# A four-stage gated block on one core: attention values and router logits from column groups, sums inverted between two block transposes, FP4 steps of the large weights on GpSimd

## The chip, the core and the metric

The kernel runs on one core of a Trainium2 chip. Its five engines are TensorE (PE in the profile; its weight loads are PEld), VectorE (DVE), ScalarE (ACT), GpSimd (POOL) and SyncE (SP), each with an instruction stream of its own; they meet through semaphores only. Transfers run on DMA queues that an engine starts. The metric is the device time of one launch in microseconds (us), the median of several runs.

## The reference

The input x has 2 x 512 tokens of 128 values, the context 2 x 32 tokens of 96 values. Four sublayers follow each other, each after a layer norm and with a gated residual:

```python
x = x + tanh(g_xattn[0]) * L0_xattn(layernorm(x), ctx)   # 16 heads of 8, 32 keys, then relu FFN 128-256-128
x = x + tanh(g_ffn[0])   * L0_ffn(layernorm(x))          # router: best of 8 experts 128-512-128, times its probability
x = x + tanh(g_xattn[1]) * L1_xattn(layernorm(x), ctx)   # ternary weights, int8 activations, two attentions, FFN
x = x + tanh(g_ffn[1])   * L1_ffn(layernorm(x))          # gated FFN 128-352-128, weights and activations in FP4

def L0_xattn(x, y):
    q, k, v = heads(x @ Wq + bq), heads(y @ Wk + bk), heads(y @ Wv + bv)
    out = merge(softmax(q @ k.T / sqrt(8)) @ v)
    return relu(out @ W1 + b1) @ W2 + b2

def L0_ffn(x):
    logits = x @ w_gate + b_gate
    ...

def bitnet_linear(x, W, b):
    i_scale = max(max(abs(x)), 1e-8) / 127               # of the whole tensor
    qx = clip(round(x / i_scale), -128, 127)
    ...

def fp4_quant_dequant(x):                                # blocks of 16 along the last dimension
    scale = max(max(abs(xb)) / 6, 1e-12)
    q = grid[searchsorted(mid, abs(xb / scale))] * sign(xb) * scale
```

## The kernel before

The kernel is one program of about 1,900 lines with five functions, one for each engine. The order on an engine is the written one, no scheduler stands between; where an engine needs something of another it waits on a semaphore (`wait_ge`), and what produces it counts that semaphore up (`then_inc`). `link` and `mark` order VectorE's own steps.

The 1,024 tokens are eight tiles (T) of 128; HT = 4 tiles make one half b, a batch element. The four sublayers run one after the other over all tokens; the change lies in the first, in the router of the second, and in preparations that run beside them. GpSimd's `rstd` (L322) serves each layer norm.

**Attention.** The 16 heads are four chunks (NC) of four heads (HC); a chunk's 4 x 32 exponentials fill 128 rows. In step i of the loop over `range(T + 4)` TensorE computes the scores of tile i (L711, 512 columns), transposes the exponentials of tile i-2 chunk by chunk (L725), multiplies those of tile i-3 by the values (L735: the chunk of `exT` is the stationary operand, `vx` moves with 36 columns, 32 of values and 4 of a mask that gives the sums of four heads) and turns the normalised result of tile i-4 over (L743). ScalarE copies the scores from PSUM (L401), takes the exponential (L434) and evacuates the transposed exponentials. VectorE takes the maximum of a tile (L1194), GpSimd subtracts it (L333). VectorE inverts the sums (`rd`, L1209) and multiplies (`oN`, L1210). After the loop ScalarE copies the turned result `oT` from PSUM, TensorE runs the four hidden matmuls (L753) and the second layer (L762), and VectorE updates the residual `xs` half by half (L1257) with the statistics of the next norm behind each half. An earlier update adds the bias b2 over all tiles (L1198, in loop step 4). `keep_clock` (L664) and `start_clock` (L681) are matmuls whose results nobody reads.

**FP4 weights.** The last sublayer's three weights lie in `pf`, 128 x 1120. Inside the attention loop VectorE takes the maxima of their blocks (`wam`, L1176, steps 5 and 6), the scales and their inverses (`wsl`, `wup`, L1184, `winv`, L1218, step 7) and the product `wv` (L1221, step 8). ScalarE takes its scaled absolute value `wab`; behind the loop VectorE takes the maximum of that with a constant (L1224; `wab` is named xgT in the trace, whose memory it uses), adds and subtracts it (L1226, L1227, which rounds) and multiplies by the scales (`wq4`, L1228, named wq in the order). TensorE transposes the nine pieces of `wq4` (L769, L779). Behind these steps on VectorE stand the scale of the context (L1232 to L1234), its codes `c` (L1252) and `cq` (L1249), and then the first residual update.

**Norm, router, routing.** After the second `rstd` VectorE (L1148) and ScalarE normalise the tiles, TensorE transposes them, and the router (L791) multiplies each tile by the gate weights (`wg`, 8 columns). VectorE converts four ternary weights (`ternary(range(4))`, L1275 and L1279, sign and code of each), then adds the bias to the logits (L1285) and takes their maximum and the one-hot choice. With that TensorE counts the routing (L800).

## Time and profile before

| what | before |
|---|---|
| median of 3 runs | 169.65 us (169.61 to 169.76) |
| the profiled execution | 170.84 us |
| its span | 168.9 us |
| granted TensorE clock, mean | 1.0 of full speed |
| TensorE busy | 156.7 us (93%) |
| VectorE busy | 127.8 us (76%) |
| ScalarE busy | 84.7 us (50%) |
| GpSimd busy | 63.6 us (38%) |
| chain that ended last | TensorE 56%, VectorE 24%, ScalarE 5%, GpSimd 5%, DMA 3%, issue 5% |

The span runs from the first to the last instruction that the profiler recorded; the time of the execution also holds what lies around it. Busy shares are means over all four sublayers, and TensorE's hold the matmuls whose results nobody reads, so they don't tell what a stage waits for. The chain that ended last is followed back from the last instruction, at each step to what released it.

### The profile page before, as it was taken

What the parts mean: (1) busy time and instruction counts of PE and PEld (TensorE: products, weight loads), DVE (VectorE), ACT (ScalarE), POOL (GpSimd) and SP (SyncE); (2) the same over time, 40 slices, a digit from 0 to 9 for tenths busy, and PEclk for the clock granted to TensorE, in tenths of its full rate; (3) what the DMA queues carried; (4) which work ended last, traced back from release to release, by engine and by line L of the source; (5) the groups of instructions that cost most, each with busy time, mean ns of one, the idle gap of its engine ahead of it and who ended that gap; (6) DMA issues with size and microseconds to landing.
All of it is one profiled execution on the core that took longest, in us unless ns stands there. A gap on an engine that the chain in (4) does not pass through costs nothing.

```text
span 168.9 us, 3331 instructions
## 1 busy us (share of the span) xinstructions
PE 156.7 (93%) x1044; PEld 110.2 (65%) x1044; DVE 127.8 (76%) x449; ACT 84.7 (50%) x214; POOL 63.6 (38%) x71
## 2 busy tenths in 40 slices
PE   7999999999999999999999899899989968789993
PEld 5874577858674989999999734564424435256663
DVE  0486477987987857899564398766898999999971
ACT  3015958758573743333331046232299625878641
POOL 1222564200400477777774022000000235799730
PEclk9999999999999999999999999999999999999999
DMA  5999900000030587777811400000000000000112
GB/s 160 360 367 344 271 8 0 4 4 0 0 124 0 147 265 214 217 200 192 240 54 50 124 0 2 0 4 0 0 2 0 4 0 0 2 0 0 31 31 62
DMA packets 8656, 14.71 MB, mean 87 GB/s; under 512 B 944, under 2 KB 4144, under 8 KB 8512
## 3 DMA queue, kind: packets, MB, share of 16 engines
q1 hardware_dynamic: 7696, 12.45, 24.0%
q0 software_dynamic: 800, 1.64, 3.2%
q10 hardware_dynamic: 144, 0.43, 0.9%
q8 instruction: 8, 0.13, 0.3%
q14 instruction: 8, 0.07, 0.1%
HBM read 12.15 MB, written 2.36 MB: 86 GB/s over the span
## 4 chain that ended last, share of the span: by engine, by line
PE 56%; DVE 24%; issue 5%; ACT 5%; POOL 5%; DMA 3%; DVEq 0%; POOLq 0%; ACTq 0%
PE psum L853 7%; PE psum L664 5%; PE psum L866 5%; PE psum L681 5%; PE psum L735 4%; PE psum L1058 3%; PE psum L711 3%; DVE hmax L1557 2%; POOL y_tokens L352 2%; PE psum L837 2%; PE psum L762 2%; PE psum L753 2%; PE psum L725 2%; DMA h1T<-y_tokens 2%; DVE st L1125 2%
## 5 line engine op out<-in xcount | busy, mean ns | idle before, releaser
L664 PE MATMUL psum<-ph 128*128 128x512 f16 x152 | 38.9, 379 | 0.7 <-DVE xs L1463 0.3
L322 POOL TENSOR_TENSOR rs<-ve,mhalf 128x4 f32<-128x4 f32 x8 | 8.3, 1034 | 63.7 <-DVE ve L1132 32.5
L664 PEld LDWEIGHTS psum<-ph 128*128 128x128 f16 x152 | 14.4, 100 | 14.1 <-issue 1.0
L339 POOL DMA_INDIRECT xg<-x_tokens,idx x13 | 13.6, 1049 | 14.2 <-DVE idx L1329 10.5
L853 PE MATMUL psum<-xgT,w1t 128*128 128x128 f32 x120 | 16.2, 279 | 0.4 <-issue 0.4
L866 PE MATMUL psum<-w,hT 128*128 x120 | 16.0, 277 | 0.0
L853 PEld LDWEIGHTS psum<-xgT,w1t 128*128 128x128 f32 x120 | 14.6, 192 | 0.8 <-issue 0.7
L866 PEld LDWEIGHTS psum<-w,hT 128*128 128x128 f32 x120 | 14.6, 192 | 0.2
L352 POOL DMA_INDIRECT y_tokens<-xg,tok_of x12 | 13.0, 1081 | 3.7 <-issue 3.4
L1359 DVE TENSOR_SCALAR hT<-psum,w1t 128x128 f32<-128x128 f32 x30 | 9.1, 345 | 6.2 <-PE psum L853 6.1
L401 ACT ACTIVATE xgT<-psum 128x128 f32<-128x128 f32 x15 | 4.2, 278 | 18.1 <-PE psum L845 14.8
L333 POOL TENSOR_TENSOR sd<-h1T,mx 128x512 f32<-128x512 f32 x8 | 9.3, 1171 | 9.5 <-DVE mx L1194 9.5
L1125 DVE BATCH_NORM_STATS2 st<-xs 128x6 f32<-128x128 f32 x32 | 7.1, 280 | 5.3 <-DMA xs<-in_x 5.1
L681 PE MATMUL psum<-blank 128*128 128x256 f16 x56 | 9.5, 341 | 1.0 <-POOL blank L317 1.0
L509 ACT ACTIVATE hT<-psum,w1t 128x128 f32<-128x128 f32 x30 | 9.3, 366 | 1.6 <-PE psum L853 1.6
L1194 DVE TENSOR_REDUCE mx<-h1T 128x16 f32<-128x512 f32 x8 | 5.5, 685 | 5.9 <-ACT h1T L401 5.9
L681 PEld LDWEIGHTS psum<-blank 128*128 128x128 f16 x56 | 6.6, 122 | 3.5 <-POOL blank L317 1.0
L711 PE MATMUL psum<-kbd,qT 128*128 128x512 f32 x16 | 8.2, 605 | 0.1
L735 PE MATMUL psum<-vx,exT 128*128 128x36 f32 x64 | 8.1, 273 | 0.0
L735 PEld LDWEIGHTS psum<-vx,exT 128*128 128x128 f32 x64 | 7.8, 192 | 0.2
L1034 PE MATMUL psum<-wgT,h1T 128*128 128x352 f32 x16 | 6.1, 483 | 1.9 <-ACT h1T L564 1.7
L464 ACT ACTIVATE xn<-xs,negm 128x128 f32<-128x128 f32 x6 | 2.0, 392 | 11.6 <-DVE negm L1142 11.6
(303 smaller groups left out, 356.8 us busy)
## 6 DMA issues: line engine op xcount, KB each, us to landing
w1t<-in_moe_w1x SPq DMA_DIRECT2D x15, 322.0 KB
pl<-in_pk_l SPq DMA_DIRECT2D x1, 1284.5 KB, 10.1
pf<-in_pk_f SPq DMA_DIRECT2D x1, 560.0 KB, 11.0
xs<-in_x SPq DMA_DIRECT2D x2, 256.0 KB, 4.7
y_tokens<-blank SPq DMA_DIRECT2D x1, 512.0 KB, 12.1
x_tokens<-xn SPq DMA_DIRECT2D x2, 256.0 KB, 2.0
h1T<-y_tokens SPq DMA_DIRECT2D x2, 256.0 KB, 3.4
pa<-in_pk_a ACTq DMA_DIRECT2D x1, 420.0 KB, 3.6
```

Source lines behind the costliest of these rows:

```text
L333: nc.gpsimd.tensor_tensor(sd[:, k], scores[:, k], spread(mx[:, k, :], M), ALU.subtract).then_inc(s["s_shifted"], 1)
L339: nc.gpsimd.indirect_dma_start(out=xg[:, t, :], out_offset=None, in_=x_tokens, in_offset=bass.IndirectOffsetOnAxis(ap=idx[:, t:t + 1], axi ...
L352: nc.gpsimd.indirect_dma_start(out=y_tokens, out_offset=bass.IndirectOffsetOnAxis(ap=tok_of[:, t:t + 1], axis=0), in_=xg[:, t, :], in_offs ...
L509: nc.scalar.activation(hT[:, t % 2, c, :], bank[t % 2][:, c * P:(c + 1) * P], ACT.Relu, bias=w1t[:, t, HID + D + c:HID + D + c + 1]).then_ ...
L664: nc.tensor.matmul(bank[k][:].rearrange("p (a b) -> p a b", b=P), HF("ones"), HF("ones").unsqueeze(1).broadcast_to([P, 4, P]), start=True, ...
L681: nc.tensor.matmul(bank[7][:, 0:2 * D], zeros[:, 0:P], zeros, start=True, stop=True)
L711: nc.tensor.matmul(bank[i % 2][:], tok(qT, i), kbd[:, i // HT].rearrange("p h m -> p (h m)"), start=True, stop=True).then_inc(s["s_psum"], 1)
L735: mm = nc.tensor.matmul(bank[4 + t % 2][:, c * VW:(c + 1) * VW], tok(exT[:, t % 2], c), vx[:, t // HT, c, :], start=True, stop=True)
L853: mm = nc.tensor.matmul(out[:, c * P:(c + 1) * P], w1t[:, t, c * P:(c + 1) * P], xgT[:, t, :], start=True, stop=True)
L866: mm = nc.tensor.matmul(bank[2 + t % 2][:, 0:D], hT[:, t % 2, c, :], w2[:, bass.ds(e, 1), c, :].rearrange("p a d -> p (a d)"), start=(c == ...
L1125: v.bn_stats(st[:, t, :], xs[:, t, :]).then_inc(s["bn_done"], 1)
L1359: v.tensor_scalar(hT[:, t % 2, c, :], bank[4 + t % 2][:, c * P:(c + 1) * P], w1t[:, t, HID + D + c:HID + D + c + 1], 0.0, ALU.add, ALU.max ...
```

## The change

**Values.** The values are computed for a pair of tiles (PAIR = 2) at a time, and with the operands exchanged: the values (or the mask) of a chunk are stationary, 32 columns wide, and the transposed exponentials of both tiles move, 256 columns in f32. Chunk c writes PSUM partitions 32c to 32c+31. `exp_sums` does this with the mask, which gives each head's sum on eight rows, `exp_values` with the values. The result thus stands with the model dimension on partitions already: TensorE's transposes L743, VectorE's `oN` and ScalarE's copies of `oT` are gone. VectorE transposes the sums in blocks of 32 x 32, inverts them at 32 columns, transposes the inverse back and multiplies once per pair. `exT` has four buffers instead of two.

**FP4 weights.** The product, the addition, the subtraction and the last product go to GpSimd; the maximum stays on VectorE. The maxima and scales of the weights stand one loop step earlier, and so does the update by b2.

**Router.** The gate weights are padded to 32 columns with zeros and are stationary in four column groups; the bias comes first, by four matmuls of one row each. VectorE transposes the logits in blocks instead of adding the bias. The nine transposes of `wq4` stand behind the router, in the place of eight matmuls of `keep_clock`.

**Else.** One ternary conversion stays ahead of the logits, three go behind the first embedding of the context; the transfer of `pf` is issued ahead of that of `pl`.

```diff
-VW = HC * DH + HC
+VW = HC * DH
+PAIR = 2
...
+            sp.dma_start(pf[:], pk_f).then_inc(d_f, 16)
             sp.dma_start(pl[:], pk_l).then_inc(d_l, 16)
-            sp.dma_start(pf[:], pk_f).then_inc(d_f, 16)
...
                 nc.gpsimd.tensor_tensor(sd[:, k], scores[:, k], spread(mx[:, k, :], M), ALU.subtract).then_inc(s["s_shifted"], 1)
+            pool.wait_ge(d_f, 16)
+            pool.wait_ge(s["w4_scales"], 1)
+            nc.gpsimd.tensor_tensor(blocks(wv[:]), blocks(pf[:]), spread(winv[:], BLK), ALU.mult).then_inc(s["w4_over"], 1)
+            pool.wait_ge(s["w4_abs"], 2)
+            pool.wait_ge(s["w4_over"], 1)
+            nc.gpsimd.tensor_tensor(wtr[:], wv[:], wab[:], ALU.add).then_inc(s["w4_over"], 1)
+            pool.wait_ge(s["w4_over"], 2)
+            nc.gpsimd.tensor_tensor(wtr[:], wtr[:], wab[:], ALU.subtract).then_inc(s["w4_over"], 1)
             for b in range(B):
                 rstd(1, b)
+            pool.wait_ge(s["w4_over"], 3)
+            nc.gpsimd.tensor_tensor(blocks(wq4[:]), blocks(wtr[:]), spread(wsl[:], BLK), ALU.mult).then_inc(s["w4_ready"], 1)
...
+            def by_chunk(p, k, stationary):
+
+                for c in range(NC):
+                    mm = nc.tensor.matmul(bank[k + p % 2][c * VW:(c + 1) * VW, 0:PAIR * P], stationary(c),
+                                          exT[:, p % 2 * PAIR:(p % 2 + 1) * PAIR, c * P:(c + 1) * P], start=True, stop=True)
+                return mm
+
+            def exp_sums(p):
+                pe.wait_ge(s["exT_ready"], PAIR * (p + 1))
...
+                by_chunk(p, 4, lambda c: C("vmask")).then_inc(s["sum_psum"], 1)
+
+            def exp_values(p):
+                by_chunk(p, 6, lambda c: vx[:, p * PAIR // HT, c, :]).then_inc(s["o_psum"], 1)
...
-                        mm = nc.tensor.matmul(bank[4 + t % 2][:, c * VW:(c + 1) * VW], tok(exT[:, t % 2], c), vx[:, t // HT, c, :],
-                                              start=True, stop=True)
-                    mm.then_inc(s["o_psum"], 1)
...
+                if i == T + 2:
+                    pe.wait_ge(d_a2, 16)
+                    hidden(0, 0)
+                if i >= 4 and i % PAIR == 0:
+                    exp_sums(i // PAIR - 2)
+                if i >= 5 and i % PAIR == 1:
+                    exp_values((i - 1) // PAIR - 2)
+            exp_values(T // PAIR - 1)
+            hidden(0, 1)
+            keep_clock(2, 2)
+            hidden(1, 0)
+            hidden(1, 1)
...
+                    link(v.transpose(sums_T[:], bank[4 + p % 2][:, 0:PAIR * P]))
+                    sums = sums_T[:].rearrange("p (b j d) -> p b j d", j=HC, d=DH)
+                    link(v.reciprocal(inverse[:], sums[:, :, :, 0]))
+                    divisor_done = mark(v.transpose(rd[:, p % 2], inverse[:].unsqueeze(3).broadcast_to([P, PAIR * HT, HC, DH])))
...
+                    v.tensor_tensor(oT[:, p * PAIR * P:(p + 1) * PAIR * P], bank[6 + p % 2][:, 0:PAIR * P], rd[:, p % 2],
+                                    ALU.mult).then_inc(s["oT_ready"], 1)
...
             dve.wait_ge(s["w4_abs"], 1)
-            link(v.tensor_scalar(wab[:], wab[:], 1.25 * 2.0 ** 22, None, ALU.max))
-            dve.wait_ge(s["w4_over"], 1)
-            link(v.tensor_tensor(wtr[:], wv[:], wab[:], ALU.add))
-            link(v.tensor_tensor(wtr[:], wtr[:], wab[:], ALU.subtract))
-            v.tensor_tensor(blocks(wq4[:]), blocks(wtr[:]), spread(wsl[:], BLK), ALU.mult).then_inc(s["w4_ready"], 1)
+            v.tensor_scalar(wab[:], wab[:], 1.25 * 2.0 ** 22, None, ALU.max).then_inc(s["w4_abs"], 1)
...
+                for g in range(P // M):
+                    at = slice(g * M, (g + 1) * M)
+                    mm = nc.tensor.matmul(bank[0][at, b * P:(b + 1) * P], pa[:, PK_A["wg"].start:PK_A["wg"].start + M],
+                                          half(xnT, b).rearrange("p (t n) -> p t n", n=P)[:, :, at], start=False, stop=b == B - 1)
...
-            ternary(range(4))
+            ternary(range(1))
             dve.wait_ge(s["logits_psum"], 1)
-            link(v.tensor_tensor(lg[:], bank[0][:, 0:T * E].rearrange("p (t e) -> p t e", e=E),
-                                 A("bg").unsqueeze(1).broadcast_to([P, T, E]), ALU.add))
...
+            link(v.transpose(lg[:].rearrange("p t m -> p (t m)"), bank[0][:, 0:T * M]))
...
             embed(0, visT, "b_d2v")
+            ternary(range(1, 4))
```

The order below is GpSimd's from the first sublayer's norm to the second stage, first of the kernel before. `rs` is the rstd of a layer norm, `sd` the shifted scores, `xg` the first gathered expert tile.

```order
L322 TENSOR_TENSOR rs<-ve,mhalf 128x4 x2
L333 TENSOR_TENSOR sd<-h1T,mx 128x512 x8
L322 TENSOR_TENSOR rs<-ve,mhalf 128x4 x2
L339 DMA xg<-x_tokens,idx 128x128 x9
L352 DMA y_tokens<-xg,tok_of 2944x128
```

And of the changed kernel; `wv`, `wtr` and `wq` are the FP4 steps, `xgT` is the memory of `wab`.

```order
L324 TENSOR_TENSOR rs<-ve,mhalf 128x4 x2
L335 TENSOR_TENSOR sd<-h1T,mx 128x512 x8
L338 TENSOR_TENSOR wv<-pf,winv 128x1120
L341 TENSOR_TENSOR wtr<-wv,xgT 128x1120
L343 TENSOR_TENSOR wtr<-wtr,xgT 128x1120
L324 TENSOR_TENSOR rs<-ve,mhalf 128x4 x2
L347 TENSOR_TENSOR wq<-wtr,wsl 128x1120
L351 DMA xg<-x_tokens,idx 128x128 x9
```

Three of the four steps now stand between the last subtraction and the second norm's two rstd, the fourth behind them and ahead of the gathers.

VectorE's order from its last work on the attention to the first residual update, before; `gm`, `isc` and `inv` are the scale of the context.

```order
L1209 RECIPROCAL rd<-psum 128x16
L1210 TENSOR_TENSOR oN<-psum,rd 128x128
L1224 TENSOR_SCALAR xgT<-xgT 128x1120
L1226 TENSOR_TENSOR wtr<-wv,xgT 128x1120
L1227 TENSOR_TENSOR wtr<-wtr,xgT 128x1120
L1228 TENSOR_TENSOR wq<-wtr,wsl 128x1120
L1232 TENSOR_REDUCE gm<-psum 128x1
L1233 TENSOR_SCALAR isc<-gm 128x1
L1234 RECIPROCAL inv<-isc 128x1
L1252 TENSOR_SCALAR c<-pa,inv 96x64
L1249 TENSOR_SCALAR cq<-c 96x64
L1257 SCALAR_TENSOR_TENSOR xs<-psum,tg,xs 128x512
```

The same stretch of the changed kernel, where the attention ends with the pair's inversion and product.

```order
L1233 RECIPROCAL inverse<-sums_T 128x32
L1234 STREAM_TRANSPOSE rd<-inverse 128x256
L1239 TENSOR_TENSOR oT<-psum,rd 128x256
L1253 TENSOR_SCALAR xgT<-xgT 128x1120
L1257 TENSOR_REDUCE gm<-psum 128x1
L1258 TENSOR_SCALAR isc<-gm 128x1
L1259 RECIPROCAL inv<-isc 128x1
L1277 TENSOR_SCALAR c<-pa,inv 96x64
L1274 TENSOR_SCALAR cq<-c 96x64
L1282 SCALAR_TENSOR_TENSOR xs<-psum,tg,xs 128x512
```

Between the maximum on `wab` and the scale of the context stood three passes over 1,120 columns; now nothing stands there, and the context's codes come next.

TensorE's order from the transposes of the normalised tiles to the routing, before (`ph` are matmuls of `keep_clock`, apart from L800).

```order
L648 MATMUL psum<-pc,xn 128x128 x4
L664 MATMUL psum<-ph 128x512
L648 MATMUL psum<-pc,xn 128x128 x4
L664 MATMUL psum<-ph 128x512
L791 MATMUL psum<-pa,xnT 128x8 x8
L664 MATMUL psum<-ph 128x512 x8
L800 MATMUL psum<-ph,oh 8x1 x8
```

And of the changed kernel (the routing, L828, follows three more matmuls of `keep_clock` behind these rows).

```order
L792 MATMUL psum<-pc,pa 32x256 x4
L656 MATMUL psum<-pc,xn 128x128 x4
L672 MATMUL psum<-ph 128x512
L656 MATMUL psum<-pc,xn 128x128 x4
L672 MATMUL psum<-ph 128x512
L799 MATMUL psum<-xnT,pa 32x128 x8
L814 MATMUL psum<-pc,wq 128x128 x2
L814 MATMUL psum<-pc,wq 96x128
L819 MATMUL psum<-pc,wq 128x128 x2
L819 MATMUL psum<-pc,wq 128x96
L819 MATMUL psum<-pc,wq 128x128 x2
L819 MATMUL psum<-pc,wq 128x96
```

The router's matmuls have 32 columns of weights and 128 that move, the bias (L792) stands ahead of the transposes, and the nine pieces of `wq4` stand where eight matmuls of `keep_clock` were.

## Rows read from the trace of the kernel before

**Rows 1.** Chain that ended last, in order of time: start us, us, what.

```profile
26.11 0.44 PE psum L725 x4
26.55 0.82 PE psum L735 x8
...
27.50 0.86 PE psum L711 x2
...
35.74 3.43 PE psum L753 x8
```

**Rows 2.** Timeline of the attention loop: start, us, engine, line, out<-in, [idle before <-releaser].

```profile
20.05 0.69 DVE L1194 TENSOR_REDUCE mx<-h1T 128x16 f32<-128x512 f32 x1 [1.38 <-ACT h1T L401]
...
22.88 1.28 DVE L1198 SCALAR_TENSOR_TENSOR xs<-pa,tg,xs 128x1024 f32<-128x1024 f32 x1
23.04 2.02 POOL L333 TENSOR_TENSOR sd<-h1T,mx 128x512 f32<-128x512 f32 x1 [1.17 <-DVE mx L1194]
...
25.15 0.72 DVE L1176 TENSOR_REDUCE wam<-pf 128x35 f32<-128x560 f32 x1
...
29.03 0.69 DVE L1194 TENSOR_REDUCE mx<-h1T 128x16 f32<-128x512 f32 x1 [0.43 <-ACT h1T L401]
...
29.80 1.05 POOL L333 TENSOR_TENSOR sd<-h1T,mx 128x512 f32<-128x512 f32 x1 [1.20 <-DVE mx L1194]
...
30.16 0.74 DVE L1184 TENSOR_SCALAR wsl<-wam 128x70 f32<-128x70 f32 x1
30.82 0.18 DVE L1184 TENSOR_SCALAR wup<-wam 128x70 f32<-128x70 f32 x1
30.88 0.63 ACT L434 ACTIVATE ex<-sd 128x512 f32<-128x512 f32 x1 [0.88 <-POOL sd L333]
31.04 0.59 DVE L1218 RECIPROCAL winv<-wup 128x70 f32<-128x70 f32 x1
```

**Rows 3.** Timeline, VectorE from the FP4 steps to the first residual update.

```profile
34.63 0.73 DVE L1224 TENSOR_SCALAR xgT<-xgT 128x1120 f32<-128x1120 f32 x1
35.40 1.32 DVE L1226 TENSOR_TENSOR wtr<-wv,xgT 128x1120 f32<-128x1120 f32 x1
...
40.03 0.25 DVE L1252 TENSOR_SCALAR c<-pa,inv 96x64 f16<-96x64 f32 x1
...
41.18 0.75 DVE L1257 SCALAR_TENSOR_TENSOR xs<-psum,tg,xs 128x512 f32<-128x512 f32 x1 [0.69 <-PE psum L762]
```

**Rows 4.** Timeline from the second norm over router and routing to the first experts.

```profile
45.34 1.85 DVE L1148 TENSOR_SCALAR xn<-xs,mv,rs 128x128 f32<-128x128 f32 x6
45.45 1.11 POOL L322 TENSOR_TENSOR rs<-ve,mhalf 128x4 f32<-128x4 f32 x1 [1.03 <-DVE ve L1132]
...
49.99 0.23 DVE L1285 TENSOR_TENSOR lg<-psum,pa 128x64 f32<-128x64 f32 x1 [0.28 <-PE psum L791]
...
51.65 0.34 PE L800 MATMUL psum<-ph,oh 128*8 128x1 f16 x8
...
60.67 0.61 DVE L1359 TENSOR_SCALAR hT<-psum,w1t 128x128 f32<-128x128 f32 x2 [1.59 <-PE psum L853]
```

**Rows 5.** Timeline, GpSimd and VectorE in the last sublayer.

```profile
138.50 0.72 POOL L367 TENSOR_TENSOR oT<-oN,qT 128x256 f32<-128x256 f32 x1 [1.07 <-ACT qT L573]
139.30 0.73 POOL L369 TENSOR_TENSOR oT<-oT,qT 128x256 f32<-128x256 f32 x1
...
139.46 0.59 DVE L1599 TENSOR_SCALAR negm<-mv 128x4 f32<-128x4 f32 x1
```

**Rows 6.** Timeline, TensorE: 32-row groups in the third sublayer, the full array in the second.

```profile
116.08 0.73 PE L972 MATMUL psum<-xnT 32*128 32x128 f32 x16
...
55.97 1.95 PE L837 MATMUL psum<-qT,xn 128*128 128x128 f32 x16
```

**Rows 7.** Groups of GpSimd instructions by line and form: xcount | busy, mean ns | idle before.

```profile
L390 POOL TENSOR_TENSOR w1t<-w,sd 128x352 f32<-128x352 f32 x3 | 2.8, 933 | 0.1
...
L372 POOL TENSOR_TENSOR h1T<-oT,xsl 128x256 f32<-128x256 f32 x3 | 1.9, 623 | 0.2
```

More of the change, by code:

```diff
@@ L438, in _ @@
                     act.wait_ge(s["exT_psum"], t + 1)
-                    if t >= 2:
-                        act.wait_ge(s["o_psum"], t - 1)
-                    evac(exT[:, t % 2, :], bank[2 + t % 2][:]).then_inc(s["exT_ready"], 1)
-            for b in range(B):
-                act.wait_ge(s["oT_psum"], HT * (b + 1))
-                evac(half(oT, b), bank[6 + b][:]).then_inc(s["oT_ready"], 1)
-                if b == 0:
-                    act.wait_ge(s["w4_over"], 1)
-                    nc.scalar.activation(wab[:], wv[:], ACT.Abs, scale=2.0 ** 22).then_inc(s["w4_abs"], 1)
+                    if t >= HT:
+                        act.wait_ge(s["o_psum"], (t - HT) // PAIR + 1)
+                    evac(exT[:, t % HT, :], bank[2 + t % 2][:]).then_inc(s["exT_ready"], 1)
+            act.wait_ge(s["w4_over"], 1)
+            nc.scalar.activation(wab[:], wv[:], ACT.Abs, scale=2.0 ** 22).then_inc(s["w4_abs"], 1)
             for b in range(B):
@@ L700, in _, with hidden @@
             start_clock(6)
-            for i in range(T + 4):
+            def hidden(b, c):
+                pe.wait_ge(s["oT_ready"], (b + 1) * HT // PAIR)
+                nc.tensor.matmul(bank[2 * b + c][:], A("W1")[:, c * P:(c + 1) * P], half(oT, b),
+                                 start=True, stop=True).then_inc(s["ff_hidden_psum"], 1)
+            def by_chunk(p, k, stationary):
[5 more added lines that the diff above has]
+                pe.wait_ge(s["exT_ready"], PAIR * (p + 1))
+                if p == 0:
+                    pe.wait_ge(s["q_ready"], B)
+                elif p >= 2:
+                    pe.wait_ge(s["oT_ready"], p - 1)
+                by_chunk(p, 4, lambda c: C("vmask")).then_inc(s["sum_psum"], 1)
+            def exp_values(p):
+                by_chunk(p, 6, lambda c: vx[:, p * PAIR // HT, c, :]).then_inc(s["o_psum"], 1)
+            for i in range(T + 3):
                 if i == 2:
@@ L764, in _, with router_bias, router @@
             keep_clock(6, 6)
+            pe.wait_ge(s["asum_ready"], 7)
+            nc.tensor.matmul(bank[3][:, 0:7], C("ones"), asum[:], start=True, stop=True).then_inc(s["wtot_psum"], 1)
+            pe.wait_ge(s["var_ready"], B + 1)
+            keep_clock(5, 6)
+            pe.wait_ge(s["var_ready"], B + 2)
+            keep_clock(2, 6)
+            keep_clock(3, 6)
+            def router_bias():
+                for g in range(P // M):
+                    nc.tensor.matmul(bank[0][g * M:(g + 1) * M, 0:T * M], pa[0:1, PK_A["bg"].start:PK_A["bg"].start + M],
+                                     C("ones", 1).unsqueeze(1).broadcast_to([1, T * M // P, P]), start=True, stop=False)
+            def router(b):
+                pe.wait_ge(s["xnT_ready"], B + b + 1)
+                for g in range(P // M):
+                    at = slice(g * M, (g + 1) * M)
+                    mm = nc.tensor.matmul(bank[0][at, b * P:(b + 1) * P], pa[:, PK_A["wg"].start:PK_A["wg"].start + M],
+                                          half(xnT, b).rearrange("p (t n) -> p t n", n=P)[:, :, at], start=False, stop=b == B - 1)
+                return mm
+            pe.wait_ge(s["ctx_q"], 1)
+            router_bias()
+            transpose_half(1, 6, 0)
+            keep_clock(1, 1)
+            transpose_half(1, 6, 1)
+            keep_clock(1, 1)
+            router(0)
+            router(1).then_inc(s["logits_psum"], 1)
             pe.wait_ge(s["w4_ready"], 1)
```

105 lines of the change are left out of this document (31 added, 74 removed).

## The prediction

> **What bounds the kernel now.** The change touches only the first third of the program, so I read the chain that ended last, in order of time, for that third, and then the timeline of the same stretch, engine by engine. In the attention loop the chain stays on TensorE: one token tile costs 0.44 for the transposes of the exponentials, 0.82 for the values, 0.86 for the next scores and the rest for turning the tile over, 2.25 us in all (from 26.11 to the end of the scores at 28.36) [rows 1]. After the last exponential (30.88 to 31.51 [rows 2]) comes a tail that ends with the four hidden matmuls at 39.17 [rows 1]; VectorE then takes the first residual, xs, at 41.18 [rows 3]. From there a fixed sequence on VectorE leads to the second rstd on GpSimd (ends 46.56), six normalisations, the router's logits (read at 49.99) and the first routing matmul at 51.65 [rows 4]. From the routing on neither the work nor its order changes, but for three weight conversions, so I take it that a shift of 51.65 arrives whole at the end. The question is when VectorE takes xs and when the routing starts.
>
> Two more readings matter. First, GpSimd and VectorE get in each other's way. The subtraction of tile 4 took 2.02 us, where the others take 1.05, and it began in the middle of VectorE's big xs update (22.88 to 24.16); the scaling wsl took 0.74 us and ended 0.05 us after GpSimd's subtraction, while wup, of the same shape, took 0.18 [rows 2]. At 139.46 a negm of only four columns took 0.59 us and ended just as GpSimd's operation did, at 140.03 to 140.05 [rows 5]. So in three places the later one waited until the whole instruction of the other was done. The VectorE operations that waited are TENSOR_SCALARs from SBUF to SBUF, the one that held GpSimd back reads two SBUF tensors. Second, matmuls on separate 32-row groups of the array run together: 16 records of 128 columns took 0.73 us, against 1.95 us for 16 records on the full array, 0.12 each [rows 6].
>
> **Attention loop.** The values become two calls per pair of tiles (sums, values), each four matmuls of 256 columns in f32, eight records, into four separate column groups. No row shows column groups. If the four run together as the row groups do, a call costs two rounds of 0.215 (half of the 0.43 that one 512-column record takes, 0.86 for two [rows 1]) and some 0.1 for entering and leaving, 0.55 us; if they queue, 8 x 0.215 = 1.72 us. I take 0.55, as the row-group row is nearest. TensorE then needs (2 x 0.86 + 2 x 0.44 + 2 x 0.55) / 2 = 1.85 us per tile, 0.4 less than now.
> The Trainium skill (TensorEngine Tiling (Array Packing), Key Properties) says that independent tiles load and multiply in parallel, which agrees with the row-group row, and that a change of the tiling mode drains the engine, which speaks against switching eight times here; I found nothing larger than the 0.1 above in the rows, and at twice that the forecast would be 0.2 us higher in the tail.
>
> But VectorE becomes the next limit. Between the maximum of tile 3 (20.05) and that of tile 7 (29.03) lie 8.98 us now [rows 2]. In the changed order VectorE has there: four maxima, 0.61 each with their overlap, 2.44; the xs update 1.2; two weight maxima, 1.28; two inversions; one product of about 0.40; and the weight scales (0.10 + 0.22 + 0.51, and about 0.5 of waiting behind GpSimd, as in the row), 1.33, now ahead of the last maximum. An inversion is a 32x32-block transpose of 256 columns, a reciprocal of 32 columns and another transpose. The trace has no such transpose. Its bounds are 0.18 (70 columns) and 0.69 (512 columns, the maximum); by length I take 0.42. The reciprocal lies at about half of winv's 0.59, 0.34. With overlaps, 0.46 + 0.38 + 0.34 = 1.18, twice 2.36. The sum is 2.44 + 1.2 + 1.28 + 2.36 + 0.40 + 1.33 = 9.0 us: the last maximum stands where it stood, and so does the last exponential, 31.51. At the upper price of the transposes it would be 1.1 us later. **Loop: 0.**
>
> **Tail up to the hidden matmuls.** From 31.51: transposes 0.65 (0.44 and the end of the pipeline), evacuation 0.65 (the exponential's 0.63 of the same shape and a hand-over), sums 0.65: 33.45. Then VectorE, 0.05 + 0.42 + 0.34 + 0.42 and three hand-overs, 34.8, the product 0.45, 35.3. The two hidden matmuls of the second half take 1.72 (half of 3.43 [rows 1]): 37.0, against 39.17. The first half, sums and values of earlier pairs fit in before that. **Tail: -2.1 us** for TensorE. With the distance of today (39.17 to 41.18) xs could be taken at 39.0.
>
> **FP4 steps on GpSimd.** Prices: with a full second operand 0.73 us for 256 columns [rows 5] and 0.933 for 352, 2.15 ns per column more, so 2.6 us for 1120; with a broadcast one 0.623 us for 256 and 1.05 for 512 [rows 2, 7], so 2.07 us. The product wv runs from the end of the last subtraction (30.85) and ScalarE's Abs after it; both are covered by the tail. VectorE's maximum on wab (0.73 [rows 3]) stands behind the last product: 35.2 to 35.95. Then on GpSimd: addition 36.0 to 38.6, subtraction 38.7 to 41.3.
> VectorE meanwhile goes on to the context codes, c and cq, two TENSOR_SCALARs from SBUF to SBUF like those that waited. Now c stands 0.86 after the hidden matmuls (39.17 to 40.03), so it comes at 37.9, in the middle of the addition, and waits until 38.65. Then cq follows, 0.03 after c, while the subtraction starts on GpSimd 0.08 after the addition (139.30 behind an operation that ended at 139.22 [rows 5]). These two are nearly tied, and behind cq, in order, queues xs. If GpSimd gets in first, cq waits to 41.35 and xs is taken at 41.3: the whole gain of the tail is given back, **+0.1 us** against 41.18.
> The Trainium skill (GPSIMD Engine Reference, Elementwise — side-by-side cycle accounting) puts a two-input operation on GpSimd at 1.96 times VectorE's time. By that the two plain ones would be no different (1.96 x the 1.32 of [rows 3] is 2.6), but the broadcast ones 2.6 instead of 2.07, and the forecast 0.5 us higher.
>
> **Normalisation to routing.** Let t be the end of the second rstd, 46.56 now, and 5.37 us after xs in either kernel. On GpSimd the product wq4 (2.07 us) now follows that rstd with no wait of its own, while VectorE's normalisations of tiles 4 and 5 wait for a semaphore from it. They are TENSOR_SCALARs of the same kind. GpSimd starts first, so I expect them to end at t + 2.4 instead of t + 0.63 (45.34 + 1.85 [rows 4]), and TensorE's transposes, which also wait for ScalarE's two tiles, to come **1.65** later; the evacuation and all behind them follow. Of the router, 8 of its 16 records stand behind the last evacuation now, 8 x 0.12 = 0.96 us at the pace of [rows 6]; in column groups it is two rounds of 128 columns, 0.22, and an entry of 0.1: **-0.6**. The bias goes ahead and is covered. The logits' first step is a transpose of 256 columns (0.42) instead of an addition (0.23 [rows 4]): **+0.2**. The nine weight transposes that now stand between router and routing, 9 x 0.12 = 1.1 us, with three fillers, fit into VectorE's 1.66 us from the logits to the one-hot (49.99 to 51.65), but only just: **0**, and 0.4 at worst. Taking the eight fillers out of there gives nothing, as VectorE's chain ends last. The three ternary conversions that move behind the first embedding are six operations of 128 columns, between 0.18 and 0.35 us each, 1.1 to 2.1 us; VectorE waits there 1.59 us for the first expert matmuls [rows 4], so they cost 0, or up to 0.5 where that cover runs out. Sum of this stage: 1.65 - 0.6 + 0.2 = **+1.25 us**. Should the two normalisations get in first, wq4 holds up the weight conversions that stand ahead of the logits on VectorE instead, for about 0.5. The swap of two weight loads costs nothing, as both are used long after they land.
>
> **Sum.** 0 + 0.1 + 1.25 = +1.35 us, say 1.4. The profiled execution took 170.84 us, 168.9 of span and 1.94 around it; by the sum it becomes 172.2 (span 170.3). The median before, 169.65, is 1.19 below the profiled execution; the same 1.4 us put on it give **171.05 us**. The case's own range is 170.25 (VectorE's normalisations get in ahead of wq4, +0.5 instead of +1.25) to 172.3 (transposes at their upper price).
>
> **Rivals.** (1) *cq slips in ahead of GpSimd's subtraction.* Then xs is taken at 39.1 and the subtraction runs beside operations that read PSUM. For it speaks that the two differ by hundredths of a us; against it, that cq must first wait for c to finish. With the 1.25 behind it: -2.1 + 1.25 = -0.85, **168.8 us**; with the normalisations ahead as well, 168.05. This is the case on the other side, and the point from which it decides is whether cq starts before 38.7. (2) *No waiting at all for these shapes.* Then wq4 hides too, and the stage of the routing gives -0.6 + 0.2: -2.1 - 0.4 = -2.5, **167.15 us**. The three waits in the trace speak against it; that none of them is of exactly these forms speaks for it. (3) *The column groups queue.* TensorE then needs 0.86 + 0.44 + 1.72 = 3.0 us per tile for the last four or five tiles, +3, and the tail has two more calls in line, +2.3: with the waits hidden in it about +5, **174.6 us**. It would mean that the change does not do what it says.
>
> **How the numbers follow.** Forecast 0.45, rival (1) 0.25, rival (2) 0.17, rival (3) 0.08, anything else 0.05. About 0.2% (0.35 us) is what a measurement of this kernel can tell from no change. Faster: nine tenths of (1), all of (2), a little of the rest, 0.40. Within 0.2%: 0.08. Slower: the forecast, (3) and half of the rest, 0.52. The range takes in the forecast's own range and rival (1), and reaches into rival (2): 167.2 to 172.3.
>
> **What would show it.** In the changed kernel's profile: the calls of sums and values at about 0.55 us (column groups); the last exponential near 30.9 (loop); the last hidden matmul ending near 37 (tail); a cq of 2 us or more, ending with GpSimd's second plain operation, and xs behind it near 41.3; the normalisations of tiles 4 and 5 ending with wq4; the routing near 53.0. An xs taken near 39 makes the forecast wrong by rival (1), and a wq4 beside which VectorE's normalisations run unhindered by rival (2).

## The result, and the profile after

The changed kernel took 172.53 us in its first four executions, 1.0164 of the time before (95% interval 1.0136 to 1.0191). Two longer series on other occasions, told below, gave 171.21 and 171.23 us beside 170.26 and 170.25 us of the kernel before: 1.0051 both times (1.0022 to 1.0080 and 1.0027 to 1.0075). Three single executions on a fourth occasion took 171.12, 171.35 and 171.55 us beside one of 169.69 us, 0.8% to 1.1% more. So the change makes the kernel slower, by about half a per cent, 0.9 us, in the longest series, and by up to 1.6% on other occasions. In the first four executions two spans are long (171.0 and 171.1 us), and in the other two 2.4 and 3.0 us lie around the span, where most executions have 1.8; why, no run shows. Ratios leave out executions that took over 1.5% more than the fastest of their kernel, among them one of codes_last and the traced one of wq4_behind_norms, whose trace shows why it was long. The forecast was 171.05 us with a range up to 172.3: the sign is right, the first measurement lies outside the range, and the sum of the tail behind the forecast is wrong, as the trace shows.

| profiled execution | before | after |
|---|---|---|
| span | 168.9 us | 169.2 us |
| TensorE busy | 156.7 us | 153.8 us |
| VectorE busy | 127.8 us | 126.8 us |
| GpSimd busy | 63.6 us | 72.7 us |

Timeline of the changed kernel from the last exponential to the first residual update; columns as in [rows 2]. [rows 1 to 3] show the same stretch before.

```profile
31.00 0.63 ACT L446 ACTIVATE ex<-sd 128x512 f32<-128x512 f32 x1 [1.39 <-POOL sd L335]
...
32.27 0.64 PE L718 MATMUL psum<-exT,vx 128*32 128x256 f32 x8
32.38 0.60 ACT L413 ACTIVATE exT<-psum 128x512 f32<-128x512 f32 x1 [0.26 <-PE psum L757]
...
32.84 1.12 PE L712 MATMUL psum<-oT,pa 128*128 128x512 f32 x2
...
33.89 0.64 PE L718 MATMUL psum<-exT,pc 128*32 128x256 f32 x8
...
34.60 0.45 DVE L1231 STREAM_TRANSPOSE sums_T<-psum 128x256 f32<-128x256 f32 x1 [1.20 <-PE psum L718]
...
35.08 0.35 DVE L1233 RECIPROCAL inverse<-sums_T 128x32 f32<-128x32 f32 x1
...
36.02 0.42 DVE L1239 TENSOR_TENSOR oT<-psum,rd 128x256 f32<-128x256 f32 x1
...
36.36 0.73 DVE L1253 TENSOR_SCALAR xgT<-xgT 128x1120 f32<-128x1120 f32 x1
36.50 0.30 PEld L712 LDWEIGHTS psum<-oT,pa 128*128 128x128 f32 x2 [0.54 <-DVE oT L1239]
36.50 1.98 PE L712 MATMUL psum<-oT,pa 128*128 128x512 f32 x4
...
37.17 2.56 POOL L341 TENSOR_TENSOR wtr<-wv,xgT 128x1120 f32<-128x1120 f32 x1 [4.15 <-DVE xgT L1253]
...
38.90 0.15 DVE L1258 TENSOR_SCALAR isc<-gm 128x1 f32<-128x1 f32 x1
...
39.28 0.50 DVE L1277 TENSOR_SCALAR c<-pa,inv 96x64 f16<-96x64 f32 x1
...
39.81 2.61 POOL L343 TENSOR_TENSOR wtr<-wtr,xgT 128x1120 f32<-128x1120 f32 x1
39.82 0.18 DVE L1274 TENSOR_SCALAR cq<-c 96x64 f16<-96x64 f16 x1
...
40.49 0.75 DVE L1282 SCALAR_TENSOR_TENSOR xs<-psum,tg,xs 128x512 f32<-128x512 f32 x1 [0.50 <-PE psum L777]
```

Three things are to be seen. The exponentials of the last tile are evacuated (copied out of PSUM) at 32.98, but the sums over them start only at 33.89: the values of the third pair and a hidden matmul stand ahead on TensorE. The context codes c wait for the end of GpSimd's addition (0.50 us instead of 0.25 [rows 3]). And then cq and the subtraction become ready together, which I call a tie. Their rows start 0.01 us apart, the subtraction's first, yet cq takes 0.18 us and isn't held up, while the subtraction takes 2.61 us, where it takes 2.56 when cq does wait (codes_last and wq4_behind_norms below). I call that "cq wins". Then xs is released by TensorE's second layer, not by the codes.

The same view from the second norm to the routing ([rows 4] before).

```profile
44.65 3.62 DVE L1177 TENSOR_SCALAR xn<-xs,mv,rs 128x128 f32<-128x128 f32 x6
...
44.76 1.11 POOL L324 TENSOR_TENSOR rs<-ve,mhalf 128x4 f32<-128x4 f32 x1 [1.02 <-DVE ve L1161]
...
45.84 2.09 POOL L347 TENSOR_TENSOR wq<-wtr,wsl 128x1120 f32<-128x1120 f32 x1
...
50.16 0.45 DVE L1310 STREAM_TRANSPOSE lg<-psum 128x256 f32<-128x256 f32 x1 [0.62 <-PE psum L799]
...
52.05 0.34 PE L828 MATMUL psum<-ph,oh 128*8 128x1 f16 x8 [0.22 <-DVE oh L1317]
```

The six normalisations end at 48.27, 2.41 us after the second rstd (45.86) and 0.34 after wq4; before it was 0.64 (46.56 to 47.20).

Since executions start some tenths apart, I compare distances. Each is a difference between two rows of one trace: first maximum (start of its row), last exponential (its end), xs (start of the first residual update), rstd (end of the second), norms (end of VectorE's last), logits (start of VectorE's first row on them), routing (start of its first matmul).

| us | before | after | codes_last | fp4_on_dve | sums_first | early_split | best2 |
|---|---|---|---|---|---|---|---|
| first maximum to last exponential | 16.52 | 16.57 | 16.57 | 16.56 | 16.57 | 16.57 | 16.57 |
| last exponential to xs | 9.67 | 8.86 | 10.95 | 10.51 | 10.04 | 8.75 | 7.99 |
| xs to rstd | 5.38 | 5.37 | 5.37 | 5.35 | 5.36 | 5.38 | 5.37 |
| rstd to norms | 0.64 | 2.41 | 2.41 | 0.64 | 2.40 | 0.64 | 0.64 |
| norms to logits | 2.79 | 1.89 | 1.89 | 2.47 | 1.89 | 2.47 | 2.04 |
| logits to routing | 1.66 | 1.89 | 1.88 | 1.88 | 1.88 | 1.88 | 1.88 |
| first maximum to routing | 36.66 | 36.98 | 39.06 | 37.41 | 38.15 | 35.68 | 34.49 |

The traces of the changed kernel and its variants agree to 0.03 us where nothing differs. Up to the routing the change costs 0.33 us: 0.05 lost in the loop, 0.8 gained in the tail, 1.77 lost in the norms, 0.9 gained up to the logits, 0.23 lost behind them.

### The profile page after: what moved, and what is told of

It is laid out like the page before. It is cut to its first block, busy times and chain, and to the rows that moved or that the text cites. A ratio compares the mean times of both kernels' runs of the same rounds, so it can differ in the third digit from the quotient of the medians.

```text
span 169.2 us, 3315 instructions
## 1 busy us (share of the span) xinstructions
PE 153.8 (91%) x1040; PEld 101.5 (60%) x1040; DVE 126.8 (75%) x443; ACT 83.4 (49%) x212; POOL 72.7 (43%) x75
## 4 chain that ended last, share of the span: by engine, by line
PE 38%; DVE 30%; issue 10%; POOL 9%; DMA 6%; ACT 5%; POOLq 0%; DVEq 0%; ACTq 0%
PE psum L881 6%; PE psum L894 5%; PE psum L689 5%; POOL sd L335 4%; PE psum L1087 3%; DMA xg<-x_tokens,idx 3%; DVE st L1154 3%; DVE hmax L1582 2%; POOL y_tokens L364 2%; DMA y_tokens<-xg,tok_of 2%; PE psum L712 2%; PE psum L672 2%; DMA h1T<-y_tokens 2%; DVE xn L1177 1%; PE psum L1063 1%
## 5 line engine op out<-in xcount | busy, mean ns | idle before, releaser
L672 PE MATMUL psum<-ph 128*128 128x512 f16 x148 | 37.9, 379 | 0.5 <-DVE oN L1686 0.2
L672 PEld LDWEIGHTS psum<-ph 128*128 128x128 f16 x148 | 13.8, 100 | 15.1 <-issue 2.0
L743 PE MATMUL psum<-kbd,qT 128*128 128x512 f32 x16 | 8.4, 619 | 0.1
L757 PEld LDWEIGHTS psum<-pc,ex 128*128 128x128 f32 x32 | 3.5, 141 | 7.0 <-ACT ex L446 6.2
L1068 PE MATMUL psum<-wuT,h1T 128*128 128x352 f32 x16 | 6.2, 472 | 1.2 <-DVE w L1777 1.0
```

Source lines behind the costliest of these rows:

```text
L672: nc.tensor.matmul(bank[k][:].rearrange("p (a b) -> p a b", b=P), HF("ones"), HF("ones").unsqueeze(1).broadcast_to([P, 4, P]), start=True, ...
L743: nc.tensor.matmul(bank[i % 2][:], tok(qT, i), kbd[:, i // HT].rearrange("p h m -> p (h m)"), start=True, stop=True).then_inc(s["s_psum"], 1)
```

## The experiments

Theory A was at first that two orders of cq and the subtraction make the executions differ; theory P, that VectorE's TENSOR_SCALARs wait for whole GpSimd instructions; theory Q, that TensorE's order took the gain of the tail. (In the text on fp4_on_dve, P is still called A.) The rivals: B, that the spread and the extra time have nothing to do with cq; C, that the column groups or the router cause the loss; N, that the normalisations are late for another reason.

**control, control2, control_b to control_d: the changed kernel itself.**

> The changed kernel once more. Its first four executions fell into two pairs: spans of 169.2 and 169.6 us (172.17 and 171.98 us) and of 171.0 and 171.1 us (172.94 and 172.89 us). Theory A (two orders): the pairs are the two orders of the context codes cq and of GpSimd's subtraction, which are ready within 0.04 us of each other; again two groups of spans, near 169.4 and near 171.0, and in the trace cq either stands beside the subtraction's start or ends with it. Theory B (not the order): the spread and the extra time have nothing to do with cq; cq looks the same in every trace.

> The changed kernel a third time, for its size: 1.6% slower at first, 0.5% in the second series. By the traces the routing stands 0.33 us later than before when cq gets in ahead of the subtraction, and 2.4 us later when it doesn't (codes_last). If the order is a toss, the spans fall into two groups about 1.5 to 2 us apart and the ratio lies between 1.002 and 1.014, according to how many executions lose. If the cause lay elsewhere, every execution would be 0.5% to 1.6% slower and the spans would form one group.

> The changed kernel, one look. cq ahead: 36.99 us from the first maximum to the routing, as in three traces of it; cq behind: about 39.0 as in codes_last.

> The changed kernel, one look. cq ahead: 36.99 us from the first maximum to the routing; cq behind: about 39.0.

> The changed kernel, one look. cq ahead: 36.99 us from the first maximum to the routing; cq behind: about 39.0.

The times and ratios are told above. In all six traces of the changed kernel (the first and these five) cq wins, and there are 36.98 to 36.99 us to the routing. The spans of the two longer series (168.0 to 170.2 us) form no two clear groups. Theory A, as an account of what this kernel usually does, falls; that single executions without a trace lost the tie is not excluded.

**codes_first and codes_last: the order forced.**

codes_first:

```diff
             pool.wait_ge(s["w4_over"], 2)
+            pool.wait_ge(s["ctx_q"], 1)
             nc.gpsimd.tensor_tensor(wtr[:], wtr[:], wab[:], ALU.subtract).then_inc(s["w4_over"], 1)
```

codes_last:

```diff
+            dve.wait_ge(s["w4_over"], 3)
             code(cq[0:DC, 0, :], c16[0:DC]).then_inc(s["ctx_q"], 1)
```

> GpSimd's subtraction waits for the context codes (one wait on ctx_q more). Theory A (two orders): every execution is like the shorter pair, span 169.2 to 169.6, xs taken near 40.5, about 172.0 us, and the spread between executions goes. Theory B (not the order): two groups of spans remain, median 172.5 us.

> The context codes cq wait for GpSimd's subtraction (one wait more on VectorE). Theory A (two orders): every execution is like the longer pair, xs taken near 42.5 instead of 40.5, span 171.0 to 171.2, about 172.9 us. Theory B (not the order): xs comes 2 us later here than in any execution of the changed kernel, and the median rises to 174 us or more.

codes_first: 171.17 us, 1.0057 (1.0022 to 1.0091), as the control beside it. Its times spread as widely (170.4 to 172.4 us against 169.8 to 172.0), its spans less (168.6 to 169.7 us against 168.0 to 170.2): with the order fixed, a spread of 2 us in the times stays. codes_last: 172.63 us, 1.0131 (1.0091 to 1.0170). GpSimd and VectorE in its timeline:

```profile
39.60 2.56 POOL L343 TENSOR_TENSOR wtr<-wtr,xgT 128x1120 f32<-128x1120 f32 x1
...
42.27 0.18 DVE L1274 TENSOR_SCALAR cq<-c 96x64 f16<-96x64 f16 x1 [2.70 <-POOL wtr L343]
42.38 0.75 DVE L1283 SCALAR_TENSOR_TENSOR xs<-psum,tg,xs 128x512 f32<-128x512 f32 x1
```

So the order that I forecast, forced here by a semaphore, moves xs 2.1 us, from 8.86 to 10.95 behind the last exponential. Of that some 1.4 us arrive in the time: 1.0131 against the 1.0051 of the control beside it.

**wq4_behind_norms and wq4_halves: wq4 moved, and cut in two.**

```diff
             pool.wait_ge(s["w4_over"], 3)
+            pool.wait_ge(s["xn_ready"], T + len(LN1_DVE))
             nc.gpsimd.tensor_tensor(blocks(wq4[:]), blocks(wtr[:]), spread(wsl[:], BLK), ALU.mult).then_inc(s["w4_ready"], 1)
```

wq4_halves takes the first 35 of the 70 blocks ahead of that wait and the others behind it.

> GpSimd's wq4 waits until VectorE's normalisations are through (one wait more). Theory P (VectorE's TENSOR_SCALARs can't start while GpSimd's long operation runs): the normalisations of tiles 4 and 5 end 0.64 us after the second rstd, as in the kernel before (46.56 to 47.20), not 2.41 after it (45.86 to 48.27); wq4 then holds up the small scalings and the sign of the first ternary weight instead, so the logits come only some 0.5 to 1.0 us earlier than in the changed kernel (4.3 us after the rstd there). Rival N (the normalisations are late for another reason): they still end 2.4 us after the rstd.

> GpSimd's wq4 in two halves of 560 columns, the first right behind the second rstd, the second when VectorE's normalisations are through. Theory P (VectorE's TENSOR_SCALARs wait for the whole GpSimd instruction in front of them): the wait halves too, the normalisations end 1.05 + 0.35 = 1.4 us after the rstd, between 0.64 (wq4 behind them) and 2.41 (whole wq4 ahead); the second half then holds up a small scaling for about 1 us. Rival: if they wait for a fixed event (a semaphore, wq4's result), they end at 0.6 or at 2.4.

> The kernel with wq4 behind the normalisations, a second look. If the race is a toss within one program, an execution of the lower group has cq at 0.2 us, xs taken 8.9 us after the last exponential (10.7 in the first look) and the routing 1.9 us nearer to the first maximum than the 38.25 us of the first look. If the program settles the order, cq ends with the subtraction again.

Timeline of wq4_behind_norms behind its norms, and where cq stands:

```profile
39.33 2.56 POOL L343 TENSOR_TENSOR wtr<-wtr,xgT 128x1120 f32<-128x1120 f32 x1
39.34 2.60 DVE L1275 TENSOR_SCALAR cq<-c 96x64 f16<-96x64 f16 x1
...
46.00 1.84 DVE L1178 TENSOR_SCALAR xn<-xs,mv,rs 128x128 f32<-128x128 f32 x6
46.10 1.11 POOL L324 TENSOR_TENSOR rs<-ve,mhalf 128x4 f32<-128x4 f32 x1 [1.02 <-DVE ve L1162]
...
47.92 2.10 POOL L348 TENSOR_TENSOR wq<-wtr,wsl 128x1120 f32<-128x1120 f32 x1 [0.72 <-DVE xn L1178]
47.95 2.10 DVE L1292 TENSOR_SCALAR wsc<-wtot 128x7 f32<-128x7 f32 x1
```

The norms end 0.63 us after the rstd, and now wsc, seven columns wide, takes 2.10 us and ends with wq4. With halves:

```profile
46.03 2.66 DVE L1180 TENSOR_SCALAR xn<-xs,mv,rs 128x128 f32<-128x128 f32 x6
46.13 1.11 POOL L324 TENSOR_TENSOR rs<-ve,mhalf 128x4 f32<-128x4 f32 x1 [1.03 <-DVE ve L1164]
47.21 1.14 POOL L348 TENSOR_TENSOR wq<-wtr,wsl 128x560 f32<-128x560 f32 x1
...
48.77 1.15 POOL L350 TENSOR_TENSOR wq<-wtr,wsl 128x560 f32<-128x560 f32 x1 [0.42 <-DVE xn L1180]
48.80 1.14 DVE L1294 TENSOR_SCALAR wsc<-wtot 128x7 f32<-128x7 f32 x1
```

One execution of wq4_halves took 172.01 us. It has 1.45 us from rstd to norms, between 0.64 and 2.41, and wsc takes 1.14: the wait is the length of the GpSimd instruction, theory P, and rival N falls. Moving wq4 off the norms brings 1.0016 (0.9985 to 1.0048), no difference from the kernel before. In both traces above cq lost the tie (xs 10.70 behind the last exponential). The second trace of wq4_behind_norms, of an execution of 170.00 us, shows the same program with cq winning:

```profile
39.38 2.63 POOL L343 TENSOR_TENSOR wtr<-wtr,xgT 128x1120 f32<-128x1120 f32 x1
39.39 0.18 DVE L1275 TENSOR_SCALAR cq<-c 96x64 f16<-96x64 f16 x1
40.06 0.75 DVE L1283 SCALAR_TENSOR_TENSOR xs<-psum,tg,xs 128x512 f32<-128x512 f32 x1 [0.50 <-PE psum L778]
```

There xs comes 8.86 us behind the last exponential and the routing after 36.42 us instead of 38.24. The spans, 168.2 and 170.0 us, lie as far apart. In this program the tie falls either way.

**fp4_on_dve: the four FP4 steps back on VectorE, the rest of the change kept.** (wv in loop step 8; addition, subtraction and last product behind the maximum, as in the kernel before.)

> All four FP4 steps back on VectorE (wv in loop step 8, the other three behind the maximum), the rest of the change kept. Theory A (GpSimd's long operations hold VectorE up): VectorE's three passes of 1.32 push the codes from 39.3 to about 41.2, so xs is taken near 42.0 (+1.5), while the normalisations no longer wait for wq4 (48.27 - 46.5 = -1.7): span 169.0, near the shorter pair of the changed kernel, and no spread. Theory C (the FP4 move costs nothing; the column groups or the router do): the time stays at 172.5 us with the routing at 52 or later although the normalisations run on undisturbed.

171.28 us, 1.0042 (1.0014 to 1.0071). The norms are undisturbed, but the three passes now stand in front of the codes with nothing to hide behind, xs +1.65 against the changed kernel. The time alone doesn't separate P from C, as it is that of the changed kernel; the stages do, as they move as P says. But the routing is 0.75 us later than in the kernel before, with the FP4 steps on the same engine as there. VectorE starts its FP4 steps behind the loop 4.73 us after the last exponential, 3.12 us in the kernel before: the pair's inversion and product keep it longer. So in this place the new attention has a price, which early_split avoids. What this also shows: without wq4's wait the logits come 2.47 us after the norms, not 1.89, as fillers and the router's bias (0.63 us on TensorE) then stand ahead of the transposes. With the bias earlier it is 2.30 (best), without five fillers as well 2.04 (best2).

**sums_first: the last sums ahead of hidden (0,0).**

```diff
-                if i == T + 2:
-                    pe.wait_ge(d_a2, 16)
-                    hidden(0, 0)
...
             exp_values(T // PAIR - 1)
+            pe.wait_ge(d_a2, 16)
+            hidden(0, 0)
             hidden(0, 1)
```

> Hidden matmul (0,0) moves from ahead of the last pair's sums to behind its values. Theory Q (the tail is missing its gain because TensorE's order puts a hidden matmul and the third pair's values ahead of the last sums): VectorE's last block transpose starts about 0.9 us earlier (2.97 us after the last exponential's end in the changed kernel, 2.1 here), the last hidden matmul ends some 0.5 us earlier, since TensorE then has three calls to do during the inversion, and xs is taken 8.4 instead of 8.86 us after the last exponential. Rival: the tail is bound by the evacuation of the last tile or by the inversion itself; then less than 0.2 us. The time is then 0 to 0.5 us below the changed kernel's.

Timeline of its tail (its last exponential ends at 31.08):

```profile
33.18 0.45 DVE L1230 STREAM_TRANSPOSE sums_T<-psum 128x256 f32<-128x256 f32 x1 [0.33 <-PE psum L718]
...
33.47 1.98 PE L712 MATMUL psum<-oT,pa 128*128 128x512 f32 x4
...
34.60 0.42 DVE L1238 TENSOR_TENSOR oT<-psum,rd 128x256 f32<-128x256 f32 x1
...
35.73 1.88 PE L712 MATMUL psum<-oT,pa 128*128 128x512 f32 x4
...
38.39 2.56 POOL L343 TENSOR_TENSOR wtr<-wtr,xgT 128x1120 f32<-128x1120 f32 x1
38.41 2.59 DVE L1276 TENSOR_SCALAR c<-pa,inv 96x64 f16<-96x64 f32 x1
```

The block transpose comes 2.10 us after the last exponential, as expected, not 2.97. The last hidden matmul ends only 0.32 us earlier (6.53 instead of 6.85 behind it), where 0.5 was expected: the product is ready at 35.02, but TensorE is at the first half's hidden matmuls and two fillers until the second half starts at 35.73. And now c itself meets the subtraction and loses, 0.02 us apart: 172.15 us, 1.0121 (1.0084 to 1.0157). Theory Q holds for VectorE's 0.87 us and for 0.32 us at the end of the tail; I didn't see which wait the codes move into.

**early_split, best and best2: the waits taken away.** early_split takes the codes in loop step 2, leaves addition and subtraction to VectorE, in its wait for the hidden layer, and puts wq4 right behind them, ahead of both rstd. best adds sums_first and the bias ahead of the fillers; best2 also drops five fillers (matmuls of `keep_clock`).

```diff
             nc.gpsimd.tensor_tensor(blocks(wv[:]), blocks(pf[:]), spread(winv[:], BLK), ALU.mult).then_inc(s["w4_over"], 1)
-            pool.wait_ge(s["w4_abs"], 2)
-            pool.wait_ge(s["w4_over"], 1)
-            nc.gpsimd.tensor_tensor(wtr[:], wv[:], wab[:], ALU.add).then_inc(s["w4_over"], 1)
-            pool.wait_ge(s["w4_over"], 2)
-            nc.gpsimd.tensor_tensor(wtr[:], wtr[:], wab[:], ALU.subtract).then_inc(s["w4_over"], 1)
+            pool.wait_ge(s["w4_over"], 3)
+            nc.gpsimd.tensor_tensor(blocks(wq4[:]), blocks(wtr[:]), spread(wsl[:], BLK), ALU.mult).then_inc(s["w4_ready"], 1)
             for b in range(B):
                 rstd(1, b)
...
+            v.tensor_tensor(wtr[:], wv[:], wab[:], ALU.add).then_inc(s["w4_over"], 1)
+            dve.wait_ge(s["w4_over"], 2)
+            v.tensor_tensor(wtr[:], wtr[:], wab[:], ALU.subtract).then_inc(s["w4_over"], 1)
```

> The maximum, the addition and the subtraction of the FP4 steps on VectorE, in its wait for the hidden layer; wv and wq4 on GpSimd, wq4 right behind the subtraction and ahead of both rstd; the context's codes are taken in loop step 2, far from GpSimd's long operations. Theory P: xs is still released by TensorE (8.7 to 8.9 us after the last exponential), wq4 ends before the first rstd, the normalisations end 0.64 us after the second rstd, and the routing stands 1.1 to 1.7 us earlier than in the changed kernel, so 0.8 to 1.3 us ahead of the kernel before: about 169.2 to 169.7 where before is 170.26. Rival C (column groups or the router bring the loss, not the FP4 steps): at or above the time of before.

> The three together: the codes in loop step 2, the FP4 steps split as in early_split, the last sums ahead of hidden (0,0), and the router's bias ahead of the fillers that wait for the statistics. By theories P and Q the gains add up, less 0.1 to 0.3 where one covers the other: routing some 1.7 us ahead of the kernel before, 168.6 us where before is 170.26. If the part behind the routing is bound by absolute times (weights, gathers) instead, less than half of that arrives.

> As best, without two fillers ahead of the hidden matmuls of the second half and three ahead of the transposes of the normalised tiles. If those fillers stand in the way (TensorE ends them 0.7 us after the last product in best), the last hidden matmul ends 0.5 us and the logits come 0.4 us earlier relative to their releasers, 0.6 to 0.9 in all: about 168.0 where before is 170. If the granted clock falls for want of them, the gain is lost in slower matmuls behind.

Timeline of early_split:

```profile
38.10 1.32 DVE L1268 TENSOR_TENSOR wtr<-wtr,xgT 128x1120 f32<-128x1120 f32 x1
39.51 2.10 POOL L340 TENSOR_TENSOR wq<-wtr,wsl 128x1120 f32<-128x1120 f32 x1 [6.87 <-DVE wtr L1268]
39.99 0.75 DVE L1284 SCALAR_TENSOR_TENSOR xs<-psum,tg,xs 128x512 f32<-128x512 f32 x1 [0.56 <-PE psum L774]
40.77 0.87 DVE L1151 BATCH_NORM_STATS2 st<-xs 128x6 f32<-128x128 f32 x4
...
44.16 1.85 DVE L1174 TENSOR_SCALAR xn<-xs,mv,rs 128x128 f32<-128x128 f32 x6
```

wq4 now runs beside the residual update, which reads PSUM, and the statistics, and neither is longer for it. The early c waits for a GpSimd subtraction too (0.59 us), but nothing hangs on it there: from the first maximum to the last exponential there are 16.57 us, as in the others. early_split: 168.88 us, 0.9940 (0.9915 to 0.9964). best: 169.04 us, 0.9935 (0.9903 to 0.9967), 35.17 us to the routing, though its experts' part was long in the trace (below). best2: 168.60 us, 0.9898 (0.9861 to 0.9934), faster than both kernels; its granted clock stays at 0.998 to 1.0 of the upper level, 2.4 GHz, without the five fillers. Rival C falls: with the FP4 steps and the codes placed elsewhere the same attention and router are 0.6% to 1% faster than the kernel before.

**before_again: the kernel before.**

> The kernel before, once more, for a second trace: the distance from the first score maximum to the routing should be 36.66 us again within 0.05, if the stages up to the routing take the same time in every execution, and the part behind it should differ by some tenths, as transfers take part in it.

36.66 us to the routing again, and 39.11 us instead of 39.80 from the first expert activation to the end of the third norm's first rstd. Over all traces of all kernels that last distance lies between 38.62 and 40.68 us without an order that follows a change; in best TensorE waits 1.0 us for a transfer there that it doesn't wait for in early_split. On the chain that ended last stand, in that part, the write of the experts' rows to `y_tokens` and its reading back. Together they take 5.80 and 5.37 us in the two traces of the kernel before, 5.48 to 6.33 in five of the changed kernel's (in control's another chain ended last), 5.33 in early_split and 6.92 in best. So much of the difference between executions behind the routing is in these transfers.

## Why the prediction missed

By its own steps:

- **Loop, 0:** 16.57 instead of 16.52 us. A call of sums or values takes 0.57 to 0.61 us in the chain, 0.55 was taken; a block transpose 0.45 and the reciprocal 0.35, 0.42 and 0.34 were taken. From the maximum of tile 3 to that of tile 7 there are 9.09 us (20.12 to 29.21), 9.0 was taken, but partly by luck: the 0.5 of waiting in that sum did not come (wsl took 0.16 us), and VectorE idles for about 0.5 us instead. The rival in which column groups queue is out.
- **Tail, -2.1 us: the step that failed.** The prediction said that "the first half, sums and values of earlier pairs fit in before that". They don't: the third pair's values and hidden (0,0) stand ahead of the last sums in TensorE's order, and VectorE's inversion starts 2.97 us after the last exponential, not 2.0. From there the estimate is good (inversion and product 1.84, 1.85 was taken), but the hidden pair ends 2.04 us after the product, not 1.72. The tail gained 0.8 us. sums_first shows that the order costs VectorE 0.87 us, of which 0.32 reach the last hidden matmul. Without the two fillers it ends 6.10 us after the last exponential (best2), against 5.5 by the prediction (37.0 - 31.51); there all four hidden matmuls run without a gap behind the last values, 3.70 us. The pairs that hidden (0,0) needs are ready at 30.16 in the changed kernel, before the last exponential starts (31.00); no run puts it there.
- **FP4 steps on GpSimd:** 2.56 to 2.61 and 2.09 us, 2.6 and 2.07 were taken. c waited for the addition as forecast. The tie behind it fell the other way: cq wins in all six traces, so rival (1) happened. It had been priced with the tail of -2.1; with the measured tail it gives -0.8 + 1.1 = +0.3, the 0.33 of the traces. The forecast order, put at +0.1, would also have cost more: xs comes 1.3 us later than before in codes_last and 1.0 us later where wq4_behind_norms lost the tie, since the subtraction depends on a product that ends 1.0 us later than I put it.
- **Normalisation to routing, +1.25 us:** +1.10. The wait for wq4 is 2.41 against "t + 2.4" and 0.64, the logits' transpose costs 0.23 where 0.2 was taken, the three moved ternaries 0 (9.02 us from routing to the first activation in either kernel). The gain ahead of the logits is 0.9, larger than 0.6. That the bias "is covered" is so only because wq4 delays the norms: in fp4_on_dve it stands ahead of the transposes.
- **A shift arrives whole at the end:** open. The traces have 0.33 us at the routing, the longer series 0.9 in the time. Six traces of the changed kernel average 39.69 us in the experts' part, two of the kernel before 39.46; with a spread of 2 us over all traces that can't settle the rest. Nor is the first comparison's 1.6% explained. Two of its four executions had spans of 171.0 and 171.1 us, within those of codes_last (169.9 to 171.6), but no trace of the changed kernel shows that order.

That the forecast of 171.05 lies close to the later medians is luck. There the kernel before stood at 170.26, not 169.65, and the rise was 0.9 us, not 1.4. At the routing the forecast has +1.35 and the traces +0.33, by two errors against each other: a tail gain that was 1.3 us too large, and a tie forecast as lost, at 2.2 us, that was won.

The Trainium skill (SBUF — State Buffer, Who interferes with whom) says that of a VectorE and a GpSimd instruction that both want the shared ports, the one that starts first keeps them to its end, and that the order of issue decides, not the operation. The traces agree where the order is clear: wsc, 0.03 us behind wq4, ends with it after 2.10 us. In the tie cq takes 0.18 us in one execution of wq4_behind_norms and 2.60 in another, where it ends with the subtraction, so the operation alone doesn't decide; which of the two was first, the rows, 0.01 us apart both times with the subtraction's ahead, don't show. The Trainium skill (GPSIMD Engine Reference, Elementwise — side-by-side cycle accounting) has a ratio of 1.96 between GpSimd's and VectorE's time for a two-input addition; here it is 2.56 / 1.32 = 1.94, but 2.09 us for the broadcast product, whose price from rows was the right one.

## What to carry to other kernels

Before moving a long elementwise step to GpSimd, list VectorE's TENSOR_SCALARs from SBUF that fall beside it, and price each at what is left of the whole GpSimd instruction; place the step beside work that reads PSUM or takes statistics. When a stage is shortened, read each engine's order between the releasing event and the end: what stands ahead in the queue sets the gain. Where two such instructions become ready together, either order can be met, as in wq4_behind_norms; move the short one away instead of estimating who wins.

## What was not expected of the hardware

A TENSOR_SCALAR of seven columns waited for a GpSimd instruction and took 2.10 us, while one of a single column (isc, 0.15 us) ran beside the addition; a reciprocal of 32 columns and a block transpose from SBUF ran beside wv undisturbed (0.35 and 0.45 us, as without it). And one program showed both orders of a tie of 0.01 us, the routing 1.8 us apart.
